# A transformer layer with linear-slot attention and eight experts: conversions in quarters, alternate banks for the shared result, statistics at a chunk's head, and an earlier start of the experts

### Which function is being tuned?

```python
xn = layernorm(x)                               # x: 4096 tokens x 1024, per core
# attention over 64 learned slots, 4 heads of 256
q, k, v = rope(xn @ Wq), rope(xn @ Wk), xn @ Wv
wk = exp(clip(xn @ sk_w1 @ sk_w2 + sk_b2)); zk = cumsum(wk)
wv = exp(clip(xn @ sv_w1 @ sv_w2 + sv_b2)); zv = cumsum(wv)
S = where(tril, q @ k.T, 0)
p = softmax(S @ wk * scale / zk)
A = where(tril, (p / zv) @ wv.T, 0)
o = A @ v
g = xn @ Wg
att = (rmsnorm(o) * gnorm_w * g * sigmoid(g)) @ Wo
# 8 experts, the best 2 per token
w, idx = top2(softmax(xn @ gate_w.T)); xs = xn * w
y = sum over the 2 of (silu(xs @ w1[e].T + b1[e]) @ w2[e].T + b2[e]) * (xs @ w3[e].T + b3[e])
z = (silu(xn @ sw1.T) * (xn @ sw2.T)) @ sw3.T   # shared expert, inner width 2048
out = x + att + y + z
```

### Which lines change?

Each of the 24 conversions is divided into four DMAs over quarters of the rows, and two are issued after every rotated pair in place of one whole conversion after every second. In the shared expert, odd chunks put their result into the two banks that held transposes, even ones into the two of before. The statistics (`bn_stats`, `bn_aggr`) of the chunk nine ahead move from the middle of VectorE's chunk to just behind the masked scores. The transposes of the first experts' rows are put among the last output products of attention; the first block's biases are loaded in the last chunk, before a weight load, and the waits that guard the experts' stage no longer include the landing of the last attention results, which is awaited later. The loads of the first two tiles of the shared expert move from the start of the experts' stage to its block 6. ScalarE does one dummy `Silu` ahead of the last transposed copy. Buffers are declared in another order, so that the early ones share no space with live ones.

```diff
+            ktok = sa("ktok", (128, D), BF16)
+            apb = sa("apb", (128, D), BF16)
...
+        def z_bank(m, half):
+
+            return qt[half][:].bitcast(F32) if m % 2 else qd[half][:]
...
             yield "apT", NTOT - 1
+            yield "xT", 0
             yield "Wo", 2 * NTOT - 2
+            yield "xT", 1
             yield "Wo", 2 * NTOT - 1
...
-        def wait_a_done(e):
+        def wait_a_read(e):
 
             e.wait_ge(S["e_wo"], 2 * NTOT)
             e.wait_ge(S["d_o"], 2 * NTOT)
             e.wait_ge(S["a_apT"], NTOT)
             e.wait_ge(S["a_VSb"], NTOT - 1)
             e.wait_ge(S["p_rope"], 8 * NTIL)
+            for q in range(8):
+                e.wait_ge(S[f"dxs{q}"], 16 * NTOT // 8)
+
+        def wait_a_done(e):
+
+            wait_a_read(e)
             e.wait_ge(S["dyo0"], 16 * NTOT // 2)
             e.wait_ge(S["dyo1"], 16 * NTOT // 2)
-            for q in range(8):
-                e.wait_ge(S[f"dxs{q}"], 16 * NTOT // 8)
...
-                    if m:
-                        e.wait_ge(S["d_zy"], 2 * m)
+                    if m >= 2:
+                        e.wait_ge(S["d_zy"], 2 * (m - 1))
+                    if m == 1:
+                        e.wait_ge(S["a_XsT"], NS * NB)
                     for kb in range(2 * KB):
                         for half in range(2):
-                            last = e.matmul(qd[half][:], hfm[:, kb, s * CH:(s + 1) * CH],
+                            last = e.matmul(z_bank(m, half), hfm[:, kb, s * CH:(s + 1) * CH],
...
                 masked_scores(c)
+                if c + 2 * NSUB + 1 < NTOT:
+                    stats(c + 2 * NSUB + 1)
                 for k in first:
                     turned(k)
...
                     clamped(c + 1)
-                if c + 2 * NSUB + 1 < NTOT:
-                    stats(c + 2 * NSUB + 1)
                 if more:
                     k_by_token(c + 1)
...
-            wait_a_done(e)
+            wait_a_read(e)
...
-                                        in1=qd[half][:], op=ALU.add).then_inc(S["d_zy"], 1)
+                                        in1=z_bank(m, half), op=ALU.add).then_inc(S["d_zy"], 1)
...
+            e.activation(out=warm[:], in_=cpool[:, 0:1], func=AF.Silu)
             gated_by_feature(NTOT - 1)
...
-                i, x = divmod(n, E)
-                e.dma_start(out=wb_d[i][x * 128:(x + 1) * 128, :], in_=we_h[i][x]).then_inc(S["dcast"], 16)
+                (i, x), half = divmod(n // 2, E), n % 2
+                for q in (2 * half, 2 * half + 1):
+                    e.dma_start(out=wb_d[i][x * 128 + 32 * q:x * 128 + 32 * (q + 1), :],
+                                in_=we_h[i][x, 32 * q:32 * (q + 1), :]).then_inc(S["dcast"], 16)
...
                 turned(n)
-                if n >= 12 and n % 2 == 0 and n // 2 - 6 < 3 * E:
-                    to_bf16(n // 2 - 6)
+                if n >= 12 and n - 12 < 2 * 3 * E:
+                    to_bf16(n - 12)
...
+            e.wait_ge(S["e_sk"], NTOT)
+            e.wait_ge(S["d_qk"], 16 * NTIL)
+            e.wait_ge(S["e_T"], NTOT)
+            biases(0)
             e.wait_ge(S["e_G"], 2 * NTOT)
             weights(1, 0)
-            wait_a_done(e)
-            biases(0)
+            wait_a_read(e)
...
-            wait_a_done(e)
-            for t in range(2):
-                tile_in(t)
             for j in range(NB):
+                if j == 6:
+                    wait_a_done(e)
+                    for t in range(2):
+                        tile_in(t)
```

More of the change, by code:

```diff
@@ L252, in build_nc @@
             Vt = [sa(f"Vt{i}", (128, D), BF16) for i in range(2)]
+            ktok = sa("ktok", (128, D), BF16)
+            apb = sa("apb", (128, D), BF16)
+            cs = [None, sa("cs1", (128, 2, TIL), F32)]
+            xnb = sa("xnb", (128, D), BF16)
+            aT = [sa(f"aT{i}", (33, TIL), BF16) for i in range(2)]
             sg = [sa(f"sg{i}", (128, D), F32) for i in range(2)]
             os32 = [sa(f"os32_{i}", (128, D), F32) for i in range(2)]
-            xnb = sa("xnb", (128, D), BF16)
-            cs = [None, sa("cs1", (128, 2, TIL), F32)]
             Smb = sa("Smb", (128, H, CH), BF16)
@@ L266, in build_nc @@
             wvT = [sa(f"wvT{i}", (128, 2, CH), BF16) for i in range(2)]
-            ktok = sa("ktok", (128, D), BF16)
             KSb = [sa(f"KSb{i}", (128, 512), BF16) for i in range(2)]
             VSb = [sa(f"VSb{i}", (128, 512), BF16) for i in range(2)]
-            apb = sa("apb", (128, D), BF16)
             apT = sa("apT", (128, KB, CH), BF16)
@@ L273, in build_nc @@
             utfs = sa("utfs", (128, 128), F32)
-            aT = [sa(f"aT{i}", (33, TIL), BF16) for i in range(2)]
             low2 = sa("low2s", (33, 512), BF16)
@@ L284, in build_nc @@
             rr = sa("rr", (128, H), F32)
+            warm = sa("warm", (128, 1), F32)
             with contextlib.ExitStack() as ssX:
@@ L329, in build_nc @@
         acs = [sb(f"acs{i}", (128, D), F32) for i in range(4)]
-        b2s = [sb("b2s0", (128, D), F32), sb("b2s1", (128, D), F32)]
-        b3s = [sb("b3s0", (128, D), F32), sb("b3s1", (128, D), F32)]
+        b2s, b3s = [None, None], [None, None]
+        for i in range(2):
+            b3s[i] = sb(f"b3s{i}", (128, D), F32)
+            b2s[i] = sb(f"b2s{i}", (128, D), F32)
         XTt = [sb("XTt0", (128, NSUB, KB, CH), BF16), sb("XTt1", (128, NSUB, KB, CH), BF16)]
@@ L745, in ranks, with by_feature @@
                          start=True, stop=True).then_inc(S["e_rank"], 1)
+            def by_feature(m):
+                e.wait_ge(S["d_xs"], m + 1)
+                if m == 0:
+                    e.wait_ge(S["a_KSb"], NTOT - 1)
+                    e.wait_ge(S["a_VSb"], NTOT - 1)
+                if m >= 2:
+                    e.wait_ge(S["a_XsT"], m - 1)
+                for kb in range(KB):
+                    last = e.transpose(qt[m % 2][:, kb * 128:(kb + 1) * 128],
+                                       xsb[m % 2][:, kb * 128:(kb + 1) * 128], idb[:])
+                last.then_inc(S["e_xT"], 1)
             for what, i in pe_order():
@@ L749, in tensor @@
                     ranks()
+                elif what == "xT":
+                    by_feature(i)
                 elif what == "T":
@@ L789, in tensor @@
                     project_out(i)
[L791 to L801, removed]
             def block(j):
@@ L844, in block @@
                     last.then_inc(S["e_x2"], 1)
-            for s in range(NS):
-                by_feature(s)
             for j in range(NB):
@@ L1620, in gpsimd @@
                 if c == NTOT - 4:
-                    e.wait_ge(S["dcast"], 16 * 3 * E)
+                    e.wait_ge(S["dcast"], 16 * 4 * 3 * E)
                     e.wait_ge(S["e_qk"], 16 * NTIL)
@@ L1648, in gpsimd @@
                     hidden_bias(j + 1)
+                    if j == 0:
+                        wait_a_done(e)
                     biases(j + 1)
@@ L1655, in gpsimd @@
                         weights(j + 2, i)
-            e.wait_ge(S["dcast"], 16 * (3 * E + 6 * 8))
+            e.wait_ge(S["dcast"], 16 * (4 * 3 * E + 6 * 8))
             for q in range(6):
```

### What did one profiled run look like?

How to read it: one execution, slowest core, us unless ns; L and a number is a source line. 1 busy time by engine, 2 the same in 40 slices (tenths; PEclk the granted TensorE clock), 3 DMA queues, 4 the chain that set the end, 5 groups by cost and what they waited for, 6 DMA issues and landing times.

```text
span 2655.8 us, 40539 instructions; the slowest of 8 cores (2591.6 to 2655.8 us)
## 1 busy us (share of the span) xinstructions
PE 2340.5 (88%) x13945; PEld 1219.2 (46%) x13945; DVE 1122.1 (42%) x2018; ACT 696.8 (26%) x1351; POOL 673.0 (25%) x657
## 2 busy tenths in 40 slices
PE   5778898788886865999999899999999999999998
PEld 2334444344443433555555555555544444444443
DVE  5646566556656432344443344444432232223222
ACT  1234434343442443222222222222210011001100
POOL 2212121212211543344444344443210010001000
PEclk9989999899998978999999999999999999999999
DMA  9647566556655246567649647533763323333321
GB/s 197 165 71 168 128 145 153 136 124 150 152 120 99 34 103 191 177 164 228 190 120 300 145 119 231 200 96 96 253 238 111 119 93 106 111 108 99 105 101 48
DMA packets 119205, 378.00 MB, mean 142 GB/s; under 512 B 45615, under 2 KB 46160, under 8 KB 112464
## 3 DMA queue, kind: packets, MB, share of 16 engines
q0 software_dynamic: 60656, 224.80, 34.4%
q1 hardware_dynamic: 58352, 150.60, 17.3%
HBM read 584.03 MB, written 146.04 MB: 275 GB/s over the span
## 4 chain that ended last, share of the span: by engine, by line
PE 68%; DVE 10%; DMA 7%; issue 6%; ACT 5%; POOL 2%; another core or an unknown queue 1%; DVEq 1%; ACTq 0%; SPq 0%; POOLq 0%
PE qa L817 10%; PE qc L828 10%; PE qd L841 10%; PE qd L888 9%; PE qc L874 8%; PE qa L867 8%; PE pj L590 6%; DMA xin<-x 2%; PE pj L579 2%; DVE rw L959 2%; ACT junk L1414 2%; DVE ru L957 1%; ACT L1424 1%; DVE apb L1053 1%; PE qt L799 1%
## 5 line engine op out<-in xcount | busy, mean ns | idle before, releaser
L817 PE MATMUL qa<-XsT,slot 128*128 128x256 bf16 x2496 | 289.5, 274 | 28.1 <-ACT hT L1498 16.5
L828 PE MATMUL qc<-slot,XsT 128*128 128x512 bf16 x1248 | 284.4, 381 | 5.7 <-DVE x3s L1278 5.7
L841 PE MATMUL qd<-slot,hT 128*128 128x512 bf16 x1248 | 282.1, 379 | 0.0
L817 PEld LDWEIGHTS qa<-XsT,slot 128*128 128x128 bf16 x2496 | 230.4, 98 | 88.9 <-issue 38.3
L579 PE MATMUL pj<-XT,slot 128*128 128x512 bf16 x1024 | 249.6, 394 | 21.1 <-DVE os L1065 9.7
L888 PE MATMUL qd<-slot,hfm 128*128 128x512 bf16 x1024 | 226.1, 379 | 45.8 <-DVE acs L1328 36.9
L590 PE MATMUL pj<-slot,XT 128*128 128x512 bf16 x1024 | 262.8, 404 | 0.5 <-DVE rw L959 0.3
L867 PE MATMUL qa<-XTt,slot 128*128 128x512 bf16 x1024 | 242.9, 380 | 2.0 <-DVE os L1285 2.0
L874 PE MATMUL qc<-XTt,slot 128*128 128x512 bf16 x1024 | 242.6, 380 | 2.2 <-DVE hfm L1318 2.2
L1508 ACT ACTIVATE ssb<-qa 128x512 f32<-128x512 f32 x128 | 76.4, 597 | 621.7 <-PE qa L867 616.8
L1278 DVE TENSOR_TENSOR x3s<-qc,b3s 128x512 f32<-128x512 f32 x156 | 100.5, 686 | 323.9 <-PE qc L828 280.2
(11 more groups left out here) (175 smaller groups left out, 2832.9 us busy)
## 6 DMA issues: line engine op xcount, KB each, us to landing
wb_d<-we POOLq DMA_DIRECT2D x24, 2048.0 KB
ys_d<-os SPq DMA_DIRECT2D x78, 512.0 KB
os<-x SPq DMA_DIRECT2D x36, 512.0 KB, 18.5
acc_d<-os SPq DMA_DIRECT2D x32, 512.0 KB
acs<-acc_d SPq DMA_DIRECT2D x32, 512.0 KB, 3.7
y<-acs SPq DMA_DIRECT2D x32, 512.0 KB, 2.6
xin<-x SPq DMA_DIRECT2D x28, 512.0 KB, 7.6
sb_d<-ws POOLq DMA_DIRECT2D x48, 256.0 KB
```

Of the source, the lines that this page charges most:

```text
L817: last = e.matmul(qa[b % 2][:, 0:TB], w1[:, kb, b * 128:(b + 1) * 128], X[:, kb, :], start=(kb == 0), stop=(kb == KB - 1))
L828: last = e.matmul(qc[half][:], X[:, kb, s * CH:(s + 1) * CH], w3[:, kb, half * 512:(half + 1) * 512], start=(kb == 0), stop=(kb == KB - 1))
L841: last = e.matmul(qd[half][:], hT[:, kb, s * CH:(s + 1) * CH], w2[:, kb, half * 512:(half + 1) * 512], start=(kb == 0), stop=(kb == KB - 1))
```

### How fast was the old version?

| what | number |
|---|---|
| times of three runs | 2655.45, 2805.72, 2897.25 us (median 2805.72) |
| the profiled execution | 2657.39 us, span 2655.8 us |
| cores, shortest to longest | 2591.6 to 2655.8 us |
| PE busy | 2340.5 us (88%) |
| DVE, ACT, POOL busy | 1122.1, 696.8, 673.0 us |
| PE busy, 150 to 300 / 300 to 450 / 600 to 750 us | 116.62 / 128.66 / 126.71 us of 150 |
| PE busy, 900 to 1030 / 1500 to 1950 / 1950 to 2656 us | 91.44 of 130 / 444.90 of 450 / 653.46 of 706 us |
| chain that ended last | PE 68%, DVE 10%, DMA 7%, issue 6%, ACT 5% |
| conversions `wb_d<-we` | 24 DMAs of 2048.0 KB |

### What happened to the run time?

Slower: a run takes 5.1% more time than it did.

The changed kernel took 2792.72 us in the median of four runs (2773.54 to 3003.57) against 2730.59 us for the kernel before, run beside it (2647.83 to 2897.25). The ratio is 1.0508, with a 95% interval of 1.0386 to 1.0629, from 2773.54, 2785.93 and 2799.52 us against 2647.83 and 2655.45 us. The range given ended at 2775 us.

A forecast was written before the change was run, and what follows sets the result against it. TensorE, busy 88% of the span, sets the end, and in attention waits for VectorE to read the logits. The sum was 2657 + 116 - 37 - 12 - 10 = 2714 us; predicted 2710 us, range 2615 to 2775.

The forecast's parts named there:

- the credit of 68 us: VectorE's old mid-chunk place for the statistics: 23 times 1.6 us of work and 30.8 us of load waits come off.
- The gross delay: Attention, chunk head: VectorE waits for the input load before reading the logits, 8 us in 23 chunks, 184 us.
- The sign of the conversions: Conversions in quarters, twice as evenly spread, let some late loads through: about 10 us less.
- The gains: Shared result in two bank pairs, 37 us less; transposes, biases and shorter wait at the stages' join, about 12 less.
- The strongest way to the other side: Loads land soon after the chunk's head, which costs 1 to 2 us a chunk; about 2610 us, no separate chance.

### Why was the prediction wrong in size and right in direction?

**The main cause.** The statistics at a chunk's head need an input tile whose load isn't there yet, and VectorE, which goes through its program in order, stands still in front of the read of the logits that TensorE waits for. Times here are those of the median core of the second die, averaged over the runs in which that die was undisturbed, where nothing else is said. Moved alone in the kernel before, the statistics took it from 2611.7 to 2751.6 us, +139.9 us. With everything else of the change kept and the input load issued ahead of the result's store, the kernel took 2574.9 us, 36.8 us less than before, and VectorE's wait for loads, 135.4 to 184.9 us over the cores of the changed kernel, was 2.7 to 9.5 us. It is the late load, not the place of the work.

**The step that failed is the credit of 68 us.** The prediction took off what the statistics had cost at their old place, 1.6 us of work in each of 23 chunks and 30.8 us of waits for loads, as if all of it had lain on the path. On the slowest core 30.6 us of it came back in TensorE's waits (for `ptb` and `wraw`, 34.4 to 3.8 us). In two kernels with whole conversions, with the statistics at the head and in the middle, 10 us came back (means of four cores, 13.1 to 2.9 us). The rest became waits of VectorE for TensorE. In the changed kernel, from 120 to 960 us:

```profile
DVE bst L929 <- DMA xin<-x: 182.0, 22, 23.5
...
DVE ktok L1053 <- PE pm L642: 33.9, 22, 4.1
DVE ptb L1023 <- PE pm L579: 31.3, 22, 1.7
```

In the kernel before, the wait at `ktok` was 4.0 us over the whole span and that at `ptb` 16.5 us for TensorE. Behind the read of the logits TensorE has its value products to do and VectorE waits for it, so an earlier VectorE is worth little there.

**The gross delay came out right partly by luck.** The prediction took 8 us of delay in each of 23 chunks, 184 us, from one chunk and the median landing time of 7.6 us. On the slowest core TensorE's waits for the logits grew by 182.5 us, and VectorE waited 184.9 us for loads. But four of those waits, of 17.5 to 23.5 us, make 82 us of it, at the chunk boundaries where a conversion goes out beside the load, and the prediction had no such waits. The common chunk cost less than 8 us: in the one looked at, the logits were read 9.5 us after the masked scores and not 3.9. With the statistics moved alone, VectorE's waits for loads were 111.9 to 141.0 us over the cores. With whole conversions TensorE's waits for the logits grew by 138 us. So the term was too high for the statistics alone; with the credit and the clock put right, the sum on those kernels is 138 - 10 + 28 = 156 us, against 184 - 68 = 116 us.

**The clock was left out.** Before, the pauses at the transposes until the logits were read were 2.8 us at most, and in 15 of 18 chunks the transposes behind them took 0.61 us, at the higher level, 2.4 GHz. After, 15 of the 18 pauses were 7 us and more, and the transposes behind all of these took 1.01 us, at the lower level, 1.2 GHz. Granted clock and busy time of the slowest core in two stretches of attention, after and then before (columns: stretch and its length, busy us of PE, PEld, DVE, ACT and POOL with counts, granted clock, DMA share, GB/s):

```profile
150.00:450.00 300.00, 191.14 (x1242) 98.08 (x1240) 129.89 (x284) 90.30 (x193) 51.91 (x60) 0.83 0.48 106
450.00:750.00 300.00, 208.28 (x1334) 107.22 (x1335) 140.39 (x305) 99.55 (x211) 58.65 (x68) 0.84 0.51 108
```

```profile
150.00:450.00 300.00, 245.28 (x1659) 125.63 (x1657) 172.00 (x382) 122.44 (x261) 54.54 (x50) 0.94 0.59 137
450.00:750.00 300.00, 252.06 (x1705) 129.22 (x1703) 172.47 (x379) 122.82 (x261) 57.43 (x53) 0.95 0.61 138
```

The clock fell from 0.94 to 0.83 in the first stretch, and the same products and transposes were busy 22.4 us longer over the span. The Trainium skill, in "TensorE: Matmul & The Clock Gate", section "What's actually happening", has an idle TensorE fall back to 1.2 GHz, half of its full clock. The trace agrees, with transposes that take 1.7 times as long behind the longer pauses.

**The sign of the conversions was wrong.** The prediction gave them -10 us, since quarters would be "twice as evenly spread". They are tied to the rotated pairs, and three pairs stand together at one chunk boundary in four, beside the issue of an input load. In the kernel with the statistics in the middle, one such load landed 33 us after issue, and VectorE waited 21.65 us for it. There, quarters after every pair took 2615.7 us, whole conversions 2565.5 us, and quarters issued four together at the old moments 2567.0 us. With the statistics at the head the difference was 18 us on one chip, in runs that spread by 47 us; on the chip of the first result the changed kernel took 2747.1 to 2761.1 us, where whole conversions weren't run.

**The gains were right.** The prediction gave 37 us for the shared result's banks and 12 us for the join of the stages. The kernel with these two parts alone was 46.2 us faster than before, and the 36.9 us of waits for the bank are gone from the trace; the two weren't run apart.

For the median core the differences are -46 for the gains, +153 for the statistics and +18 for the conversions. They add up to the +125 us of the changed kernel by the way they are taken, so the sum proves nothing further. The prediction's -49 + 116 - 10 is +57. Of the 68 us between them, 37 are the statistics, 28 are the conversions and 3 the gains; that this is the number of the credit too is chance. By the slowest core in the runs of the ratio, the changed kernel took 2785.9 us in the median, some 134 us above the kernel before. The strongest way to the other side, loads that land soon after the head because smaller conversions no longer hold them back, didn't occur.

### What carries over to other kernels?

Before work that needs a load is moved ahead in an engine that goes through its program in order, read when the load is issued, and on what its issue hangs. Here it stood behind the store of the chunk before, and moving the load ahead of the store in its queue turned +125 us into -37 us. Time that an off-path engine saves behind its last critical step is not to be taken off the sum; ask which engine it will wait for instead. To spread DMAs, set their issues against the moments at which other engines' loads are issued, and not only against the program's steps: smaller conversions that came up beside a load cost 50 us, and the same ones issued 1.6 us or more behind it cost nothing that could be measured.

### What did the runs show of the hardware?

In the kernel with quarters after every pair and the statistics in the middle, a 512 KB load that lands in 7.0 us in the median took 33 us, with six conversions, each 512 KB of output, issued from 1 us ahead of it to 9 us behind it. Six aren't needed. On one core each of six kernels, 20 of the 29 loads with a conversion issued from 2.9 us ahead of them to 1.2 us behind them took 10.6 to 33.0 us to land; of the 103 others, one took 12.1 us and the rest at most 9.9 us. A whole conversion did the same: one issued 0.4 us behind a load in the kernel before went with 20.6 us. What in the DMA engines makes the load late is open. The Trainium skill, in "DMA: Bandwidth & Descriptors", section "Queues, rings and completion order", has each DMA engine take turns between its queues packet by packet. No run here shows whether turns were held.

Converting in four DMAs instead of one took the same time when issued together (2567.0 against 2565.5 us), though GpSimd spent 1.99 us on the four issues and 0.52 us on the one.
